# A recommendation tower on one core: last job in halves, rows and dense copies moved at the start, first W1 load moved

## The edit

Four things are changed. In the tower's last job the 256 samples are taken as two halves of 128: half 0's pairs, first and second layer are placed among the products of the last tile and the turning on VectorE, half 1's after it, and each step of a half has PSUM banks of its own. In the first period (group 1) all four row groups of the even tile and the lookup of table 4 stand ahead of the three pair steps, on TensorE and ScalarE. At the start the first tile's rows are turned two groups behind the eighth lookup and two behind the ninth, and the two copies of dense columns stand ahead of the tenth lookup's copy. The first load of W1's pair slices waits for tile 1's products and is issued behind the ids of tables 4 and 5 of group 2.

The diff, cut: where "..." stands under `if group > 1:` the old sequence follows unchanged, one level deeper; of the last job's hunks the removed lines are left out (they stand in the kernel above).

```diff
@@ -129,10 +129,12 @@
         lookup_ps = [bank(f"lookup_ps{i}") for i in range(2)]
         gram_ps = [bank(f"gram_ps{i}") for i in range(2)]
         tower_ps = [bank(f"tower_ps{i}") for i in range(2)]
-        last_pairs = rows_ps + gram_ps[0:1]
-        last_layer1 = lookup_ps + tower_ps
-        last_layer2 = rows_ps
-        last_layer3 = gram_ps[1]
+
+        last_pairs = rows_ps
+        last_layer1 = [[out[:, 0:P] for out in lookup_ps + tower_ps],
+                       [out[:, 0:P] for out in (rows_ps[0], gram_ps[0], gram_ps[1], lookup_ps[1])]]
+        last_layer2 = [[lookup_ps[0][:, m * P:(m + 1) * P] for m in range(N2)], [out[:, 0:P] for out in tower_ps]]
+        last_layer3 = rows_ps[1]
         first_index_landed, index_landed = sem("first_index_landed"), sem("index_landed")
         raw_landed = [sem(f"raw_landed{u}") for u in range(NO)]
@@ -248,6 +250,7 @@
                     sp.wait_ge(tower_done, step_at("layer1", N1 - 1, job - 1) + 1)
                 else:
                     sp.wait_ge(lo_ready, lo_through(NO - 1))
+                    sp.wait_ge(gram_done, 4)
                 for c in range(ZSLICES):
                     at = 2 * D + job % 2 * NPAIRS + sum(ZROWS[:c])
                     sp.dma_start(w1_slices[0:ZROWS[c], c, :], w1[at:at + ZROWS[c], :]).then_inc(w1z_landed, 16)
@@ -290,13 +293,14 @@
             sp.dma_start(w2s[:], w2.rearrange("(c p) n -> p c n", p=P)).then_inc(weights_landed, 16)
             for u in range(EARLY):
                 load_ids(NO + u)
-            load_w1z(0)
             for group in range(1, GROUPS):
                 if group >= 2:
                     load_dense(group)
                 if group < LAST:
                     for u in range(EARLY if group == 1 else 0, NO):
                         load_ids(table_at(group + 1, u))
+                        if group == 1 and u == EARLY + 1:
+                            load_w1z(0)
                         if u == 1 and group >= 2:
                             store_y(group - 2)
                 load_w1z(group)
@@ -427,9 +431,9 @@
             pe.wait_ge(ident_ready, 1)
             for u in range(NO):
                 lookup(0, u)
-                if u == NO - 2:
-                    for q in range(TGROUPS):
-                        turn_rows(0, q)
+                if u >= NO - 3 and u < NO - 1:
+                    turn_rows(0, 2 * (u - NO + 3))
+                    turn_rows(0, 2 * (u - NO + 3) + 1)
             gram(0, 0, 0)
             turn_rows(1, 0)
             turn_rows(1, 1)
@@ -454,18 +458,27 @@
                     if not (group == 1 and u < EARLY):
                         lookup(group + 1, u)
-                ahead(0)
-                turn_rows(even, 0)
-                pairs(0, job)
-                ahead(1)
-                turn_rows(even, 1)
-                pairs(1, job)
-                ahead(2)
-                turn_rows(even, 2)
-                pairs(2, job)
-                ahead(3)
-                turn_rows(even, 3)
-                ahead(4)
+                if group > 1:
...
+                else:
+                    turn_rows(even, 0)
+                    turn_rows(even, 1)
+                    ahead(4)
+                    turn_rows(even, 2)
+                    turn_rows(even, 3)
+                    for n in range(ZSLICES):
+                        pairs(n, job)
@@ -514,44 +527,70 @@
             gram(odd, 0, 0)
             layer2(1, job)
             gram(odd, 0, 1)
+            layer3(job)
+
+            def last_columns(half):
+                return slice(half * P, (half + 1) * P)
+
+            def last_pair_rows(half):
+                pe.wait_ge(products_turned, (TILES - 1 + half) * SIDE)
+                for c in range(ZSLICES):
+                    mm = nc.tensor.transpose(last_pairs[half][0:ZROWS[c], c * P:(c + 1) * P],
+                                             by_sample[:, half, ZAT[c]:ZAT[c] + ZROWS[c]], ident[:])
+                mm.then_inc(last_done["pairs"], 1)
+
+            def last_dense(half, m):
+                nc.tensor.matmul(last_layer1[half][m], w1d[:, m * P:(m + 1) * P], dense_t[:, LAST % 2, last_columns(half)],
+                                 start=True, stop=False)
+
+            def last_first_layer(half, m):
+                for c in range(ZSLICES):
+                    mm = nc.tensor.matmul(last_layer1[half][m], w1_slices[0:ZROWS[c], c, m * P:(m + 1) * P],
+                                          by_pair[0:ZROWS[c], c, last_columns(half)], start=False, stop=(c == ZSLICES - 1))
+                return mm
+
+            def last_second_layer(half, m, c):
+                return nc.tensor.matmul(last_layer2[half][m], w2s[:, c, m * P:(m + 1) * P], h1[:, c, last_columns(half)],
+                                        start=(c == 0), stop=(c == N1 - 1))
+
+            last_pair_rows(0)
             gram(odd, 1, 0)
+            pe.wait_ge(lookup_copied, table_at(LAST, NO - 1) + 1)
+            pe.wait_ge(w1z_landed, GROUPS * 16 * ZSLICES)
+            pe.wait_ge(last_copied["pairs"], ZSLICES)
+            last_dense(0, 0)
+            last_first_layer(0, 0).then_inc(last_done["layer1"], 1)
             gram(odd, 1, 1)
+            for m in range(1, N1):
+                if m == 2:
+                    pe.wait_ge(tower_copied, LAST * NSTEPS)
+                last_dense(0, m)
+                last_first_layer(0, m).then_inc(last_done["layer1"], 1)
+            for m in range(N2):
+                for c in range(N1):
+                    pe.wait_ge(last_copied["layer1"], c + 1)
+                    mm = last_second_layer(0, m, c)
+            mm.then_inc(last_done["layer2"], 1)
+            last_pair_rows(1)
+            pe.wait_ge(gram_copied, 2 * TILES)
             for m in range(N1):
+                last_dense(1, m)
+            pe.wait_ge(last_copied["pairs"], 2 * ZSLICES)
+            for m in range(N1):
+                last_first_layer(1, m).then_inc(last_done["layer1"], 1)
             for c in range(N1):
+                pe.wait_ge(last_copied["layer1"], N1 + c + 1)
                 for m in range(N2):
+                    mm = last_second_layer(1, m, c)
                     if c == N1 - 1:
                         mm.then_inc(last_done["layer2"], 1)
+            pe.wait_ge(last_copied["layer2"], 2 * N2)
             for c in range(N2):
                 mm = nc.tensor.matmul(last_layer3[0:1, 0:GROUP], w3s[:, c:c + 1], h2[:, c, :], start=(c == 0), stop=(c == N2 - 1))
             mm.then_inc(last_done["layer3"], 1)
@@ -642,12 +681,13 @@
                     make_one_hot(u + 1)
                 if u + AHEAD < NO:
                     upper_part(u + AHEAD)
+                if u >= NO - 3 and u < NO - 1:
+                    copy_rows(0, 2 * (u - NO + 3))
+                    copy_rows(0, 2 * (u - NO + 3) + 1)
                 if u == NO - 2:
-                    for q in range(TGROUPS):
-                        copy_rows(0, q)
                     make_one_hot(NO - 1)
-            copy_dense(0)
-            copy_dense(1)
+                    copy_dense(0)
+                    copy_dense(1)
             copy_rows(1, 0)
             copy_rows(1, 1)
             copy_products(0, 0)
@@ -666,20 +706,31 @@
                     if not (group == 1 and u < EARLY):
                         copy_lookup(group + 1, u)
-                ahead(0)
-                copy_rows(even, 0)
-                copy_pairs(0, job)
-                ahead(1)
-                copy_rows(even, 1)
-                copy_pairs(1, job)
-                ahead(2)
-                copy_rows(even, 2)
-                copy_pairs(2, job)
-                copy_dense(even)
-                ahead(3)
-                copy_rows(even, 3)
-                copy_dense(odd)
-                ahead(4)
+                if group > 1:
...
+                else:
+                    copy_rows(even, 0)
+                    copy_rows(even, 1)
+                    copy_dense(even)
+                    copy_dense(odd)
+                    ahead(4)
+                    copy_rows(even, 2)
+                    copy_rows(even, 3)
+                    for n in range(ZSLICES):
+                        copy_pairs(n, job)
@@ -724,19 +775,38 @@
             relu2(1, job)
             copy_products(odd, 0)
             copy_y(job)
+
+            def last_copy_pairs(half):
+                act.wait_ge(last_done["pairs"], half + 1)
+                for n in range(ZSLICES):
+                    nc.scalar.copy(by_pair[0:ZROWS[n], n, half * P:(half + 1) * P], last_pairs[half][0:ZROWS[n], n * P:(n + 1) * P]
+                                   ).then_inc(last_copied["pairs"], 1)
+
+            def last_relu1(half, m):
+                nc.scalar.activation(h1[:, m, half * P:(half + 1) * P], last_layer1[half][m], ACT.Relu, bias=b1s[:, m:m + 1]
+                                     ).then_inc(last_copied["layer1"], 1)
+
+            def last_relu2(half, n):
```

(117 more changed lines are left out.)

## The program it belongs to

```python
# r_dense (2048,128); ids (2048,26); 26 tables of 1,000 to 125,000 rows x 128; W_top1 (607,512), W_top2 (512,256), W_top3 (256,1)
e = jnp.stack([tbl_f[ids[:, f]] for f in range(26)], axis=1)
combined = jnp.concatenate([r_dense[:, None, :], e], axis=1)           # (2048, 27, 128)
inter = jnp.einsum('bnd,bmd->bnm', combined, combined)
z = jnp.concatenate([r_dense, inter[:, I, J]], axis=1)                 # I, J: upper triangle, 351 pairs
h = jnp.concatenate([z, r_dense], axis=1)
h = jnp.maximum(h @ W_top1 + b_top1, 0.0)
h = jnp.maximum(h @ W_top2 + b_top2, 0.0)
y = h @ W_top3
```

## The kernel as it stood

| | |
|---|---|
| median of 3 runs | 383.58 us (380.54 to 383.95) |
| profiled execution, its own time | 385.57 us |
| its span in the profile | 383.8 us |
| TensorE busy | 356.0 us (93%) |
| VectorE busy | 258.5 us (67%) |
| GpSimd busy | 251.1 us (65%) |
| ScalarE busy | 173.0 us (45%) |
| TensorE busy, 115 to 320 us | 204.87 of 205 us |
| granted clock, 60 to 75 and 75 to 95 us | 0.89 and 0.91 of full |
| granted clock, other stretches | 1.00 of full |

### Profiler output for the unedited kernel

One profiled execution on the slowest core, in us unless ns is written; L12 is line 12 of the kernel. 1 busy time (PEld: TensorE's weight loads), 2 busy tenths in 40 slices (PEclk: granted clock), 3 DMA queues, 4 the chain that ended last, 5 costly groups with the idle time before them and its releaser, 6 DMA issues.

```text
span 383.8 us, 14201 instructions
## 1 busy us (share of the span) xinstructions
PE 356.0 (93%) x6020; PEld 309.8 (81%) x6020; DVE 258.5 (67%) x1052; ACT 173.0 (45%) x319; POOL 251.1 (65%) x264
## 2 busy tenths in 40 slices
PE   0997985969999999999999999999999999999877
PEld 0775674958888988899888988899888988888755
DVE  4988984785386967499495976599495985640330
ACT  2599784134433534335442544235333445234423
POOL 4778877777777777777777777777777777500000
PEclk9999999898999999999999999999999999999999
DMA  7999946122252522652243522643234522500200
GB/s 198 254 231 231 289 126 173 52 58 55 53 163 75 153 56 59 167 151 69 55 137 94 160 56 58 171 133 84 58 91 133 165 51 58 141 1 3 78 4 0
DMA packets 25452, 41.69 MB, mean 109 GB/s; under 512 B 6347, under 2 KB 15699, under 8 KB 25389
## 3 DMA queue, kind: packets, MB, share of 16 engines
q1 hardware_dynamic: 17052, 23.73, 22.8%
q0 software_dynamic: 8192, 16.79, 17.2%
q10 hardware_dynamic: 144, 0.26, 0.3%
HBM read 40.75 MB, written 0.01 MB: 106 GB/s over the span
## 4 chain that ended last, share of the span: by engine, by line
PE 86%; DMA 5%; ACT 4%; DVE 3%; issue 2%; SPq 0%; DVEq 0%
PE lookup_ps L350 40%; PE gram_ps L377 12%; PE tower_ps L409 9%; PE rows_ps L361 7%; PE tower_ps L417 7%; PE tower_ps L407 4%; DMA ids_all<-in_ids_wide 3%; DVE work L780 2%; PE tower_ps L424 2%; DMA rows<-in_tbl 1%; PE tower_ps L393 1%; PE rows_ps L543 1%; PE lookup_ps L536 1%; PE tower_ps L536 1%; DVE one_hot L769 1%
## 5 line engine op out<-in xcount | busy, mean ns | idle before, releaser
L326 POOL DMA_INDIRECT rows<-in_tbl,index x256 | 250.2, 977 | 81.7 <-issue 76.8
L769 DVE TENSOR_SCALAR one_hot<-ids_all,row_number 125x256 fp32r<-125x256 int32 (+1 forms) x587 | 192.3, 397 | 46.0 <-PE lookup_ps L350 38.9
L350 PE MATMUL lookup_ps<-one_hot,part_hi 125*128 125x256 f32 (+1 forms) x602 | 169.0, 313 | 12.5 <-DVE part_lo L758 12.0
L350 PE MATMUL lookup_ps<-one_hot,part_lo 125*128 125x256 f32 (+1 forms) x602 | 162.2, 302 | 0.1
L350 PEld LDWEIGHTS lookup_ps<-one_hot,part_hi 125*128 125x128 f32 x602 | 116.6, 194 | 22.7 <-issue 12.5
L350 PEld LDWEIGHTS lookup_ps<-one_hot,part_lo 125*128 125x128 f32 x602 | 116.8, 194 | 3.9 <-issue 0.3
L780 DVE STREAM_TRANSPOSE work<-work 128x32 f32<-128x32 f32 x416 | 54.1, 193 | 63.9 <-ACT work L592 63.4
L567 ACT COPY features<-lookup_ps 128x256 f32<-128x256 f32 x60 | 39.5, 670 | 74.1 <-PE lookup_ps L350 74.1
L377 PEld LDWEIGHTS gram_ps<-features 128*26 128x26 f32 x4096 | 43.0, 103 | 22.1 <-issue 14.7
L377 PE MATMUL gram_ps<-features 128*26 128x26 f32 x4096 | 52.0, 191 | 5.7 <-issue 2.5
L409 PE MATMUL tower_ps<-work,w1z 105*128 105x256 f32 (+1 forms) x168 | 41.0, 379 | 0.0
(11 more groups left out here) (54 smaller groups left out, 148.5 us busy)
## 6 DMA issues: line engine op xcount, KB each, us to landing
ids_all<-in_ids_rows SPq DMA_DIRECT2D x60, 128.0 KB
rows<-in_tbl,index POOLq DMA_INDIRECT x256
ids_all<-in_ids_wide SPq DMA_DIRECT2D x9, 256.0 KB
w1z<-in_w SPq DMA_DIRECT2D x8, 252.0 KB
w1z<-in_w SPq DMA_DIRECT2D x8, 240.0 KB
rows<-in_tbl SPq DMA_DIRECT2D x4, 448.0 KB
w1z<-in_w SPq DMA_DIRECT2D x8, 210.0 KB
work<-in_tbl SPq DMA_DIRECT2D x2, 560.0 KB
```

What stands on the lines that cost most here:

```text
L326: nc.gpsimd.indirect_dma_start(rows[:, k % RING, i, :], None, tables[GATHERED[n]], bass.IndirectOffsetOnAxis(ap=index[:, tile * NG + n:til ...
L350: mm = nc.tensor.matmul(lookup_columns(k), part[:, c, :], one_hot_of(i), start=(c == 0 and part is part_hi[u]), stop=(c == slices[u] - 1 a ...
L769: nc.vector.tensor_scalar(one_hot_of(i), ids_of(k)[0:ROWS, :], row_number[0:ROWS, int(slices[u] != min(slices)), c:c + 1], None, ALU.is_eq ...
```

## Forecast, written ahead of the run

The prediction took TensorE to bound the kernel. Its terms, 1.5 + 1.8 + 1.7 + 2.0 = 7.0 us, of which 6.5 were trusted, gave 377.1 us, range 373.5 to 380.8.

## Timing with the edit

Change in run time: -1.5%.

The changed kernel takes 377.0 us (median of 4 runs, 375.54 to 378.09) against 383.76 us before (median of 4, 380.54 to 387.04). The ratio is 0.985, with a 95% interval of 0.981 to 0.990. The profiled span fell from 383.8 to 375.2 us, so the two traces differ by more (8.6 us) than the medians (6.8 us). The ratios in this document, and the medians of the kernel before that later sections compare with, leave out runs over 1.5% above the fastest of the same kernel, here the one of 387.04 us. A ratio is an estimate of its own and not the quotient of the two medians.

The account below looks back on a forecast made before the run.

Parts of the forecast that it names:

- Faster by over 1%: Whole kernel: forecast outcome given chance 0.77, against 0.19 for within 1% and 0.04 for slower by over 1%.
- The start, 1.5 us: First tile's turns and first products: split turns and earlier dense copy save 1.5 of 2.55 us of TensorE idleness.
- The gate that I expected: Start: ScalarE's one-hots for the last table gate the last lookup, so only 1.5 of 2.55 us is counted.
- The W1 load, 1.8 us: Inside the first products: moving the load after tile 1's products recovers 1.8 of 3.8 us of gap and slow lookup.
- The first period, 1.7 us: Wait of about 3.2 us for VectorE's turning is filled; ScalarE's copies become the limit; 1.7 us saved.
- The tail, 2.0 us: Last job: half 0 goes under VectorE's turning, where TensorE idled 2.24 us; 2.0 us less by TensorE's work.
- a loss of 1.6 us for a later turning: Tail: half 0's first step delays the last gram, and so the turning, by about 1.6 us.
- The way to the other side: W1 load lands too late for the first layer, id loads queue behind, gap stays, last turning starts late: near 385 us.

Follow-up runs that it names:

- the kernel that ran beside it: Changed kernel with the last tile's two last product halves together, ahead of half 0's first layer: 376.6 us, ratio 0.979.

## Review

### Why the prediction was right, and which of its terms were not

The forecast was 377.1 us and the median is 377.0 us. Faster by over 1% was right as well. That the number came out to 0.1 us is luck: of the four terms (1.5 for the start, 1.8 for the W1 load, 1.7 for the first period, 2.0 for the tail, 7.0 in sum, of which 6.5 were trusted) the second was worth nothing, and the last two were worth more than I counted, in the traces that show the slower clock.

**Main cause.** The change fills two places where TensorE idled for VectorE's turning of products, and behind which its granted clock could fall to 0.50 of full, 1.2 GHz. With the last job put back alone the kernel took 379.9 us, 2.9 more than the changed kernel and 3.3 more than the kernel that ran beside it; the kernel before with nothing but the halves took 379.8 us, against 382.9. With the first period's order put back alone it took 378.3 us, 1.3 to 2.3 more, and its trace shows 3.4 us more there. The granted clock, which every run has on record as its mean, agrees over all these executions and not only in the profiled ones. It was 0.982 to 0.996 in the 37 runs with neither part (the kernel before, and that kernel with the W1 load moved), 0.991 to 0.996 in the 12 runs with one of the two, and 0.995 to 1.000 in the 24 runs with both, 20 of them at 1.000. As an estimate, the typical 0.987 of the kernel before over 382 us is 10 us at half clock, which costs up to 5 us. Beyond these two places the traces show 1.5 us at the start, which the times do not confirm.

**The start, 1.5 us.** I took the split turns and the earlier dense copies to save 1.5 of 2.55 us, since ScalarE's one-hots gate the last lookup. From the end of the eighth lookup to the first products 12.5 us pass in all six traces with the new start and 14.0 in all five with the old one. In the traces the size was right, the reasons only in part. 1.3 of the 1.5 us come from the turns: the wait of 1.01 us for a row copy is gone. The gate that I expected hardly shows, since TensorE waited at most 0.2 us at a time for ScalarE's one-hots. And the dense copy was never much of the wait in front of the first products, which fell only from 1.54 to 1.45 us: the last lookup's own copy takes 1.2 us of it in both kernels, the dense copy took 0.3. The medians do not resolve the start: with the start put back alone the kernel took 376.6 us, no more than the changed kernel, and with start and W1 load put back 378.8.

**The W1 load, 1.8 us. This step failed.** I read the gap of 2.36 us in the first products as late instructions behind the W1 and id loads, and forecast that moving the load recovers part of it and of the slow clock behind it. Moved alone, in the kernel before, it changed the time by a factor of 1.002 (0.998 to 1.006); put back alone in the changed kernel it left 376.7 us, with the DMA engines 93% to 100% busy from 58 to 62 us and a gap of 1.36 us. Two more traces with the old start and the W1 load in its old place show gaps of 0.95 and 1.06 us and full clock. A gap of 2.36 us is in one of eleven profiled executions, and 0.8 to 1.5 us in each of the others. Of the 8.5 us between the two traces this accident is 2.5, and it had tempted me to a term of 1.8. The half of the reading that speaks of instructions has support in the traces. In all eleven a 16 KB transfer of the instruction queue ends 1.2 to 1.5 us before this gap does, and the gap was longest where that transfer started latest: 2.35 us behind the first products in the kernel before, 1.0 to 1.9 us behind them in the ten others. In the kernel before it is this row of the DMA queues from 63 to 64 us (packets, MB, share of 16 engines), and there is none of this queue from 64 us to the gap's end at 66.01:

```profile
q8 instruction: 1, 0.02, 7.1%
```

What made it late there stays open. With the id loads at that place it started 1.8 and 1.9 us behind the first products in two traces with the new start (with and without the W1 load), and 1.0 and 1.1 us behind in two with the old one, so the loads may have a part in it, but none that the times show.

**The first period, 1.7 us: right mechanism, too small by the traces.** The lookup and the turns fill the wait, and ScalarE's copies become the limit, as said: TensorE waited 1.7 us for a lookup's copy and 1.0 for a pair slice's. But the stretch from tile 1's last copy to the lookup of table 5 fell by 2.7 us between the two traces, and over all traces it is 13.0 to 14.0 us in the four with the old order and 10.3 to 10.9 in the seven with the new one. The term had left out the clock: with the old order put back it was at 0.50 of full over the 5 us behind the wait, and four turns took 0.85 us instead of 0.44. It fell there in all four traces with the old order, behind waits of 3.5 to 4.0 us. By the medians this part is worth 1.0 to 2.3 us, which would fit the 1.7; why they show less than the traces stays open.

**The tail, 2.0 us: between the two sizes that the traces show, for a cause that I had not named.** With full clock the halves shorten the tail from 18.0 to 16.7 us, 1.3 us and not 2.0; passes of 128 columns cost a little over half of one with 256 (16 of them 1.95 to 2.00 us against 3.62), and to go from the layer to the products and back costs TensorE about 0.5 us. The term also carried a loss of 1.6 us for a later turning. The turning did start later, by 1.9 us against the products around it, but that cost nothing: it ended at 365.4 us, while TensorE was busy with half 0's second layer until 365.9. With the last products placed together the turning started 1.4 us earlier against them, and the tail gained 0.5 us, from one such switch and return less. What made the tail worth more is the clock: behind the same idleness of 2.24 us it held in two traces with the old last job (18.0 us, and 18.6 with an unrelated gap of 0.6 us) and fell in the third, to a mean of 0.72 over 6 us and a tail of 19.75 us. With the halves there is no such idleness, and the tail took 16.7 us in all seven traces that have them in this order.

The Trainium skill, "TensorE: Matmul & The Clock Gate", Part 1, has two levels, 1.2 and 2.4 GHz, and says that the number of slow matmuls at a kernel's start differs between runs of the same kernel. The traces agree on the levels, with four turns in 0.85 or 0.44 us; of the variation they show the like in the middle of a kernel, with one tail of 18.0 us and one of 19.75 behind the same wait.

**The way to the other side** was a W1 load that lands too late for the first layer. It did not come: no wait on it stands in the trace. The one thing near it was VectorE, which waited 0.63 us for ids queued behind the load, off the chain.

### What to carry to other kernels

An idle stretch of two to four microseconds on TensorE costs its length and, in many executions, more while the clock is at half behind it: 1.4 us for one lookup behind the 2.36 us gap, 1.7 us for eight passes behind a wait of 2.24. Price such a gap with both, and expect the second part to come and go between runs; the mean granted clock of every run tells how often it comes, where a few traces cannot. Before explaining a gap that names no releaser, look at it in a second trace of the same code: here one execution showed 2.36 us, and the load that I blamed for it was worth nothing. Cut the chain at events that both kernels have, and add the stretches; that separates what a change did (1.5, 2.7 and 1.3 us at the start, in the first period and in the tail) from what the run happened to do.

### What the runs showed of the hardware that I had not expected

The end of the eighth lookup varies between executions more than most effects measured here: it lay between 44.4 and 48.4 us in eleven traces, though the kernels do not differ in front of it. In ten of them the chain in front of it last waits for a 256 KB load of ids, which took 11.4 to 13.9 us. The long middle, from the first period's lookup of table 5 to the products behind the last but one job's second layer, takes 267.2 to 269.2 us with TensorE busy for 249.0 to 249.3 of the 250 us from 95 to 345, in the four traces looked at, and shows no clear order by the end of that lookup, so a start that is won by 2 us need not appear whole in one span.

Halving a ScalarE operation saves little: relus of 128 x 256 out of PSUM take 0.47 us each and those of 128 x 128 0.37 us.
